# Layer norms of two expert stages done per batch inside the attentions, on GpSimd

## The diff under test

- The layer norms before both expert stages leave the end of the attentions. As soon as a batch's output and statistics are there, GpSimd computes 1/sqrt of the variance for that batch alone (an integer first guess and three Newton steps, each a small operation that waits for the one before) and scales the rows. LX and the router products RL of batch b-2 are put among the steps of batch b.
- Layer 0's 1/norm for the cosine router comes from the variance, by another such chain on GpSimd, in place of a sum of squares on VectorE.
- The router products put tokens on the output rows at once (the activations are the stationary operand), so the transposes of the logits (step R on TensorE) fall away.
- Layer 0's experts go over the first four batches with all eight experts and then over the last four, where before they went expert by expert. Gates of the first half are computed during batch 6 of the attention, those of the second half after the second hidden step.
- The weights of layer 0's experts are loaded during batch 5 of the attention and split during batches 6 and 7; their tiles lie differently in SBUF for that.

```diff
+            if b >= 2:
+                order += {3: [("LX", s, b - 2)], 6: [("RL", layer, b - 2)]}.get(u, [])
             if b + 2 < B:
                 transposes, keys, values = context(n + 2)
                 order += {1: transposes, 3: keys, 10: values}.get(u, [])
             if u == 8 and b + 1 < B:
                 order.append(("MT", n + 1))
+            if layer == 0 and b >= 6:
+                order += {4: [("V", 2 * b - 12)], 7: [("V", 2 * b - 11)]}.get(u, [])
+            if layer == 0 and b == 6 and u == 9:
+                order += [("R", 0, 0), ("G", 0, 0)]
         order += [("PV", n, v) for v in range(UNITS - 3, UNITS)] + [("OE", n)]
-    order += [("O1", n0 + B - 1), ("O2", n0 + B - 1), ("O3", n0 + B - 1)]
+    last = n0 + B - 1
+    order += [("O1", last), ("LX", s, B - 2), ("O2", last), ("RL", layer, B - 2), ("O3", last)]
     return order
 def norm_order(s):
-    order = [("LS", s)] + [("LX", s, b) for b in range(B)]
-    if s % 2:
-        order = order[:6] + [("RL", s // 2, 0)] + order[6:] + [("RL", s // 2, 1)]
-    return order
+    return [("LS", s)] + [("LX", s, b) for b in range(B)]
...
-    order = [("V", 0), ("R", 0), ("G", 0)] + [("V", c) for c in range(1, 4)]
-    steps = [(e, half) for e in range(E) for half in range(2)]
+    steps = [(e, half) for half in range(2) for e in range(E)]
+    order = []
     for i, (e, half) in enumerate(steps):
         order.append(("H0", e, half))
         if i >= 1:
             pe, ph = steps[i - 1]
             order += [("Y0", pe, ph * 4 + j) for j in range(4)]
         order.append(("HS", e, half))
-        if i == 1:
-            order += [("GT", 0, 0), ("GT", 0, 1)]
-        if 2 <= i < 2 + B:
-            order.append(("GB", 0, i - 2))
+        order += {0: [("LX", 1, B - 1)], 1: [("RL", 0, B - 1), ("R", 0, 1), ("G", 0, 1), ("GT", 0, 0)],
+                  9: [("GT", 0, 1)]}.get(i, [])
+        if 2 <= i < 6 or 10 <= i < 14:
+            order.append(("GB", 0, i - 2 if i < 6 else i - 6))
...
-    order = [("R", 1), ("G", 1), ("PS",), ("BB",)]
+    order = [("LX", 3, B - 1), ("RL", 1, B - 1), ("R", 1, 0), ("G", 1, 0), ("PS",), ("BB",)]
...
-            elif s == ("LS", 1):
-                sp.wait_ge(attn_done, 1)
+            elif s == ("ST", 5, 8):
+                sp.wait_ge(qm_ready, B)
                 sp.dma_start(e0_raw[:, 0].rearrange("p e (k h) -> p (e k) h", k=2),
...
+        def scale(ins):
+            scale_count[0] += 1
+            ins.then_inc(scale_step, 1)
+            pool.wait_ge(scale_step, scale_count[0])
+        scale_count = [0]
+        def inverse_root(v, y, t):
+            scale(pool.tensor_scalar(y.bitcast(I32), v.bitcast(I32), -0.5, 1597463007.0, ALU.mult, ALU.add))
+            for _ in range(3):
+                scale(pool.tensor_scalar(t, v, y, y, ALU.mult, ALU.mult))
+                scale(pool.tensor_scalar(t, t, -0.5, 1.5, ALU.mult, ALU.add))
+                scale(pool.tensor_tensor(y, y, t, ALU.mult))
+        def norm_rows(l, b):
+            s = 2 * l + 1
+            pool.wait_ge(stats_ready, B * l + b + 1)
+            v, y, t = (rs[:, i, b:b + 1] for i in range(3))
+            scale(pool.tensor_scalar(v, mv[:, b, 1:2], LN_EPS, None, ALU.add))
+            inverse_root(v, y, t)
+            if l == 1 and b == 0:
+                pool.wait_ge(qs_loaded, 4 * 16 * 12)
+            if l == 0 and b >= 3:
+                pool.wait_ge(product, job[("LX", s, b - 3)] + 1)
+            dst = xna[:, b, 0:D] if l else xn[:, b % 3]
+            pool.tensor_scalar(dst, xres[:, b], mv[:, b, 0:1], y, ALU.subtract, ALU.mult).then_inc(xn_ready, 1)
+            if l == 0:
+                v, z, t = (cs[:, i, b:b + 1] for i in range(3))
+                scale(pool.tensor_scalar(t, mv[:, b, 1:2], y, y, ALU.mult, ALU.mult))
+                scale(pool.tensor_scalar(v, t, float(D), 1e-24, ALU.mult, ALU.max))
+                inverse_root(v, z, t)
+                pool.tensor_copy(v, z).then_inc(scales_ready, 1)
         for l in range(2):
             n0 = l * B
             if l == 1:
                 if l == 1:
                     mask_row(n)
             max_rows(n0)
-            for n in range(n0 + 2, n0 + B):
-                masked_queries(n)
-                max_rows(n - 1)
+            for b in range(B - 2):
+                masked_queries(n0 + b + 2)
+                max_rows(n0 + b + 1)
+                if b >= 1:
+                    norm_rows(l, b - 1)
                 if l == 1:
-                    mask_row(n)
+                    mask_row(n0 + b + 2)
             max_rows(n0 + B - 1)
+            for b in range(B - 3, B):
+                norm_rows(l, b)
...
         def router_products(s):
             dst = begin(s)
-            _, l, half = s
-            done(("LX", 2 * l + 1, 4 * half + 3))
+            _, l, b = s
+            done(("LX", 2 * l + 1, b))
             done(("PC", 0))
             cols = slice(0, 16) if l == 0 else slice(16, 24)
-            wide = 16 if l == 0 else 8
-            split_matmul(dst[0:wide, 0:HALF], [(both(rtw, A, k, cols),
-                                                both(xT, A, k, slice(half * HALF, half * HALF + HALF)))
-                                               for k in range(DT)]).then_inc(product, 1)
-        def router(s):
-            dst = begin(s)
-            l = s[1]
-            done(("RL", l, 1))
-            wide = 16 if l == 0 else 8
-            for b in range(B):
-                ins = pe.transpose(dst[0:S, 16 * b:16 * b + wide], gT[0:wide, b * S:(b + 1) * S], ident[0:wide, 0:wide])
-            ins.then_inc(product, 1)
+            split_matmul(dst[0:S, 0:16 if l == 0 else 8],
+                         [(both(xT, A, k, slice(b * S, b * S + S)), both(rtw, A, k, cols)) for k in range(DT)])\
+                .then_inc(product, 1)
...
         def hidden0(s):
             _, e, half = s
-            i = 2 * e + half
+            i = E * half + e
             if i >= 3:
                 pe.wait_ge(h_act, i - 2)
             pe.wait_ge(v_split, e // 2 + 1)
+            done(("LX", 1, 4 * half + 3))
...
         def experts0_high(s):
             c = s[1]
             act.wait_ge(loaded_e0, 32)
-            act.activation(e0[0][:, :, 2 * c:2 * c + 2], e0_raw[:, :, 2 * c:2 * c + 2], ACT.Copy).then_inc(v_high, 1)
+            if c >= 2:
+                act.wait_ge(st_ready, UNITS * (c + 4))
+            act.activation(e0_hi[:, c], e0_raw[:, :, 2 * c:2 * c + 2], ACT.Copy).then_inc(v_high, 1)
         def router_exp(s):
-            if s[1] == 0:
-                square_root((rs[:, 0], rs[:, 1]))
-            act.wait_ge(shifted, s[1] + 1)
-            act.activation(gw[:, 3], gw[:, 2], ACT.Exp).then_inc(exp_gate, 1)
+            act.wait_ge(shifted, gates_no[s[1:]])
+            rows = group(s)
+            act.activation(gw[:, 3, rows], gw[:, 2, rows], ACT.Exp).then_inc(exp_gate, 1)
...
-                dst = xna[:, c, 0:D] if i == 3 else xn[:, c % 3]
-                ins = dve.tensor_scalar(dst, xres[:, c], mv[:, c, 0:1], rs[:, 1, c:c + 1], ALU.subtract, ALU.mult)
-                ins.then_inc(xn_ready, 1)
-                if i == 1:
-                    dve.wait_ge(xn_ready, B * i + c + 1)
-                    after(dve.tensor_tensor_reduce(sqj[:], xn[:, c % 3], xn[:, c % 3], 1.0, 0.0, ALU.mult, ALU.add,
-                                                   ssq[:, c:c + 1]))
-            for c in range(3) if b == 0 else (b + 2,):
+                dve.tensor_scalar(xn[:, c % 3], xres[:, c], mv[:, c, 0:1], rs[:, 1, c:c + 1], ALU.subtract, ALU.mult)\
+                    .then_inc(xn_ready, 1)
+            for c in () if i % 2 else range(3) if b == 0 else (b + 2,):
...
             after(dve.bn_stats(stats[:, b], xres[:, b]))
-            after(dve.bn_aggr(mv[:, b], stats[:, b]))
+            dve.bn_aggr(mv[:, b], stats[:, b]).then_inc(stats_ready, 1)
             if b == B - 1:
-                dve.tensor_copy(rs[:, 3], rs[:, 2]).then_inc(attn_done, 1)
+                dve.wait_ge(stats_ready, n + 1)
+                dve.tensor_copy(rs[:, 3], mv[:, :, 0]).then_inc(attn_done, 1)
...
         def router_out(s):
             src = begin(s)
-            _, l, half = s
+            _, l, b = s
             wide = 16 if l == 0 else 8
-            dve.tensor_copy(gT[0:wide, half * HALF:(half + 1) * HALF], src[0:wide, 0:HALF]).then_inc(split_done, 1)
+            dve.tensor_copy(lg[:, b, 0:wide], src[0:S, 0:wide]).then_inc(split_done, 1)
         def choices(s):
             l = s[1]
-            src = begin(s)
-            wide = 16 if l == 0 else 8
-            dve.tensor_copy(lg[:, :, 0:wide], src[0:S, 0:16 * B].rearrange("p (b c) -> p b c", b=B)[:, :, 0:wide])\
-                .then_inc(split_done, 1)
-            dve.wait_ge(split_done, job[s] + 1)
-            z, top, low, _, pick, _, pr = (gw[:, i] for i in range(7))
+            rows = group(s)
+            n = rows.stop - rows.start
+            dve.wait_ge(split_done, job["RL", l, rows.stop - 1] + 1)
```

(74 more changed lines are left out.)

8 lines of the change are left out of this document (5 added, 3 removed).

## What the kernel has to compute

```python
x = x + tanh(g_xattn[0]) * L0_xattn(layernorm(x), ctx, fside, ...)
x = x + tanh(g_ffn[0]) * L0_ffn(layernorm(x), w1, b1, w2, b2, centroids, w_route)
x = x + tanh(g_xattn[1]) * L1_xattn(layernorm(x), ctx, ctx, mask, ...)
x = x + tanh(g_ffn[1]) * L1_ffn(layernorm(x), Wr, br, W1, b1, W2, b2, W3, b3)

def L0_ffn(x, ...):
    x_norm = x / max(norm(x), 1e-12)                  # per token
    logits = x_norm @ c_norm.T + x @ w_route.T         # 8 + 8 columns for the router
    gates = softmax(keep the two largest of logits)
    h = gelu(x @ w1[e] + b1[e])                        # 256 -> 128, each expert
    return sum_e gates[:, e] * (h @ w2[e] + b2[e])     # 128 -> 256

def L1_ffn(x, ...):
    logits = x @ Wr + br
    w = softmax(two largest logits)
    return sum over the two chosen e of w * ((silu(x @ W1[e] + b1[e]) * (x @ W2[e] + b2[e])) @ W3[e] + b3[e])
```

## The kernel as it stood

| | before |
|---|---|
| median of 3 runs | 789.34 us (786.07 to 792.76) |
| profiled execution | 789.2 us, span 787.5 us, mean granted TensorE clock 0.88 |
| TensorE matmul busy in the span | 612.8 us (78%) |
| VectorE / ScalarE / GpSimd busy | 514.1 / 399.3 / 153.6 us |
| 186 to 206 us, late in layer 0's attention | TensorE 16.78 of 20 us, ScalarE 17.32, granted clock 1.00 |
| 224 to 234 us, norm of layer 0's experts | TensorE 5.89 of 10 us, VectorE 8.18, clock 0.50 |
| 234 to 256 us, router and first experts | TensorE 15.18 of 22 us, VectorE 15.96, clock 0.63 |
| 256 to 306 us, experts of layer 0 | TensorE 48.01 of 50 us, clock 1.00 |
| 346 to 490 us, attention of layer 1 | TensorE 123.20 of 144 us, VectorE 92.78, GpSimd 32.53, clock 0.93 |
| 490 to 525 us, norm and router of layer 1's experts | TensorE 11.60 of 35 us, VectorE 24.88, clock 0.54 |

### Its profile

The page is one execution under the profiler, slowest core; times in us unless marked ns, Lnnn a source line. Parts: engine busy times, 40 slices in busy tenths (PEclk is TensorE's granted clock), DMA queues, the critical chain, the costliest instruction groups (busy, mean ns, idle before and its releaser), DMA issues.

```text
span 787.5 us, 14547 instructions
## 1 busy us (share of the span) xinstructions
PE 612.8 (78%) x4619; PEld 499.1 (63%) x4619; DVE 514.1 (65%) x1373; ACT 399.3 (51%) x704; POOL 153.6 (20%) x154
## 2 busy tenths in 40 slices
PE   1647888889746995858999897500799999999994
PEld 0535777777625784627777775200688888888883
DVE  5467476777267867454777674661677877778861
ACT  1311777778825332305555556221666776666750
POOL 8222103110000000252142210146010111111111
PEclk9966899999856998768999999555899999999997
DMA  5442354332040020373454220133975552553212
GB/s 136 106 105 57 79 116 106 93 77 60 2 122 0 20 58 1 86 195 84 100 136 100 67 59 3 45 100 104 343 224 154 146 178 56 164 168 90 50 15 55
DMA packets 59279, 76.02 MB, mean 97 GB/s; under 512 B 8554, under 2 KB 53974, under 8 KB 59190
## 3 DMA queue, kind: packets, MB, share of 16 engines
q1 hardware_dynamic: 54278, 70.61, 32.5%
q0 software_dynamic: 4928, 4.49, 3.4%
HBM read 79.38 MB, written 8.72 MB: 112 GB/s over the span
## 4 chain that ended last, share of the span: by engine, by line
PE 57%; DVE 13%; issue 9%; ACT 8%; DMA 4%; POOL 3%; SPq 3%; DVEq 0%; ACTq 0%; POOLq 0%
PE bank L632 34%; PE bank L895 4%; PE bank L745 3%; PE bank L758 3%; SPq L391 3%; DVE junk L1229 3%; ACT pT L997 3%; PE bank L722 2%; POOL x_slots L604 2%; PE bank L870 2%; PE bank L879 2%; PE bank L674 1%; PE bank L767 1%; DMA qm<-nm 1%; DMA xres<-in_x_dram 1%
## 5 line engine op out<-in xcount | busy, mean ns | idle before, releaser
L1390 DVE TENSOR_TENSOR e_lo<-e_raw,e_hi 128x1024 fp32r<-128x1024 f32 x100 | 119.0, 1219 | 17.6 <-ACT e_hi L1047 17.6
L1047 ACT ACTIVATE e_hi<-e_raw 128x1024 fp32r<-128x1024 f32 x100 | 103.6, 1053 | 23.2 <-DMA e_raw<-in_L_ffn_W_dram 20.4
L722 PE MATMUL bank<-ks,qm 98*100 98x362 f32 x256 | 90.7, 396 | 9.4 <-DMA ks<-k_hi 3.1
L745 PE MATMUL bank<-qm,ks 98*128 98x200 f32 (+1 forms) x384 | 80.0, 295 | 13.1 <-DMA qm<-nm 8.0
L1002 ACT ACTIVATE pT<-bank,maskT 128x400 f32<-128x400 f32 (+1 forms) x96 | 56.3, 594 | 41.3 <-PE bank L745 40.3
L745 PEld LDWEIGHTS bank<-qm,ks 98*128 98x128 f32 (+1 forms) x384 | 63.3, 194 | 20.9 <-issue 13.1
L1229 DVE CUSTOM_DVE_ANT_0 junk<-bank,mrow 100x361 f32<-100x361 f32 x128 | 61.0, 529 | 21.7 <-PE bank L722 19.4
L612 POOL DMA_INDIRECT sums<-yo,goal x20 | 31.1, 1556 | 200.1 <-DVE yo L1463 167.2
L632 PE MATMUL bank<-e_hi,xst_hi 128*128 128x512 f32 x160 | 67.3, 421 | 3.5 <-DVE e_lo L1390 2.8
L1229 DVE CUSTOM_DVE_ANT_0 junk<-bank,fnat 100x361 f32<-100x361 f32 x128 | 60.6, 529 | 11.1 <-PE bank L722 11.1
L722 PEld LDWEIGHTS bank<-ks,qm 98*100 98x100 f32 x256 | 43.7, 181 | 32.3 <-DVE mx L1229 21.3
(11 more groups left out here) (262 smaller groups left out, 1440.8 us busy)
## 6 DMA issues: line engine op xcount, KB each, us to landing
e_raw<-in_L_ffn_W_dram SPq DMA_DIRECT2D x100, 512.0 KB
ks<-k_hi SPq DMA_DIRECT2D x128, 90.5 KB, 2.2
w<-in_L_ffn_W_dram SPq DMA_DIRECT2D x20, 512.0 KB
ks<-k_lo SPq DMA_DIRECT2D x64, 90.5 KB, 2.2
cnat<-in_ctx_dram SPq DMA_DIRECT2D x16, 256.0 KB, 2.8
qs<-q_hi SPq DMA_DIRECT2D x32, 100.0 KB, 2.2
x_slots<-w_raw SPq DMA_DIRECT2D x1, 2580.0 KB, 12.0
xs<-x_slots SPq DMA_DIRECT2D x20, 129.0 KB, 2.2
```

Of the source, the lines that this page charges most:

```text
L722: pe.matmul(bank[2 + x_ % 3][0:S, 0:NK + 1], qm[n % 3][:, h, :], ks[n % 3][:, h // 2, :], start=True, stop=True).then_inc(sn_ready, 1)
L745: ins = pe.matmul(bank[U % 2][0:KT[t], c:c + 2 * S], ks[n % 3][:, g2, 128 * t:128 * t + KT[t]], qm[n % 3][:, 2 * g2:2 * g2 + 2, :], start= ...
L1047: act.activation(e1[j % 2][0][:, c], e1_raw[:, c], ACT.Copy).then_inc(r_high, 1)
L1390: dve.tensor_tensor(e1[j % 2][1][:, c], e1_raw[:, c], e1[j % 2][0][:, c].bitcast(F32), ALU.subtract)\
```

## Measured

Run time went up by 4.0%.

The kernel is slower. Before: median 791.05 us of 4 runs (786.07 to 795.8). After: median 823.69 us of 4 runs (820.48 to 824.96). The ratio is 1.0397, with a 95% interval of 1.0347 to 1.0448.

What follows compares the result with a forecast made beforehand. Two handovers behind the attentions, each a serial chain, were taken to bound the kernel: 22 us saved in layer 0 plus 9 in layer 1, less 16 added, gives 15 us saved, 774 us, range 762 to 786.

Steps and rivals of the forecast that it cites:

- 27 us between the last statistics and the first output product of layer 0, 22 us saved: Layer 0's handover after the attention: last norm hidden, first output 5 us after the last statistics, 22 us saved.
- 15 us in layer 1, 9 us saved: Layer 1's handover from statistics to the router's transposes: only the last batch left, logit transposes gone, 9 us saved.
- GpSimd needs 4 us for a batch: The last batch's norm on GpSimd: about eleven dependent one-element operations and one row operation, 4 us in all.
- 7 us of added products in layer 0 and 4 us of weight splits: Inside layer 0's attention: transposes, router products and shared banks' waits add 7 us, expert splits 4 us on ScalarE.
- an exponential among the gelus: The exponential among the gelus: two table loads and a wait, 3 us, partly hidden.
- 7 us of added products in layer 1: Inside layer 1's attention: two transposes, six small products and shared banks' waits in each batch add 7 us.
- The way it could end slower, masked queries and maximum rows held back by GpSimd, 798 us: GpSimd's chains delay both and shared banks stall TensorE 2.5 us per batch: 40 us against 31 saved; slower, chance 0.08.

## Afterwards

### Why the prediction was wrong

The prediction was 774 us, 15 us faster, from 22 and 9 us saved behind the two attentions and 16 us of added cost inside them. The kernel took 823.7 us against 791.1. By the traces 25.9 us were saved behind the attentions and 59.1 us added inside them, 17.6 in layer 0 and 41.5 in layer 1. The step that failed is the cost inside layer 1's attention: 7 us, for TensorE's added products as work, with nothing for what waits behind GpSimd's norm in each batch.

**The main cause.** GpSimd carries out its list in order, and the change put each batch's norm ahead of layer 1's mask row for the batch after next. The norm waits for statistics that come late in a batch, then takes 4.9 us (eleven dependent operations of 0.19 to 0.34 us, 3.6 us in all, and one of 1.25 us on 100x256). The mask row, 1.13 us, comes behind it, and VectorE can't begin its next row maxima without it; TensorE's score products wait for those. VectorE idled 30.9 us for mask rows, against 2.2 us before, and TensorE 20.5 us for VectorE's row maxima. The longest of VectorE's waits, 11.3 us, holds 7.2 us in which GpSimd stood at the first norm for transfers of queries, over whose tiles' memory it writes the scaled rows. Moving the mask row ahead of the norm, one line, took the kernel from 823.7 to 803.6 us; putting only that delay into the kernel before took it from 790.4 to 811.1 us. Both ways the wait is worth about 20 us. The two are not quite the same wait: the delay that was put in had no transfer of queries in it, and five waits of 4.3 us for the mask row.

By the Trainium skill, page "PSUM — Partial Sum Buffer", section "Engine vs sequencer instructions", the queues of ScalarE, VectorE and GpSimd are strictly first in, first out. GpSimd's timeline agrees: the mask row's start at 422.94 us follows the scaled rows' start at 421.62, although nothing of the norm is needed for it.

**The second cause.** The transposes of a batch's scaled rows and its router products stand in TensorE's list two batches behind. The prediction priced them by work, 1 us a batch. In layer 1 they cost 18.5 us: with the mask row first, the attention takes 127.3 us, and 108.8 us with these products moved behind it. One batch later in the list, with the same work, it takes 116.7 us, and the kernel 790.7 us, the same as before the change. So 10.6 us went with TensorE standing at a transpose until GpSimd had scaled the rows: 9.1 us of idle time against 1.8, and matmuls that took 3.6 us less in all at a granted clock of 0.93 in place of 0.89. The longest such wait, 4.7 us, is again that of the queries' transfers, for which GpSimd waited 6.5 us in this kernel before it wrote the first batch. The 7.9 us that are left (116.7 against 108.8) are the products themselves and small waits. As work the price of 1 us was right: at a clock of 1.00 the products add 1.1 us to TensorE's busy time in a batch, and 1.6 us to the batch.

With both waits mended the kernel is as fast as before and not 15 us faster: its trace still has 28.0 us of growth in the attentions (128.6 us against 111.0 in layer 0, 116.7 against 106.3 in layer 1), against 25 us saved behind them.

Point by point:

- *27 us between the last statistics and the first output product of layer 0, 22 us saved.* The right place, size too large: the first output product starts 7.9 us after the last statistics, where 5 was forecast, and from these statistics to the end of the experts the stage fell from 88.7 to 70.9 us, 17.7 us. The prediction held the last norm to be hidden behind the first half. It was not: the transposes of batch 7 stand behind the first hidden product in TensorE's list, and TensorE waited 4.6 us there for GpSimd.
- *15 us in layer 1, 9 us saved.* Right: from the last statistics to the first scattered row it fell from 27.4 to 19.25 us, 8.2 us.
- *GpSimd needs 4 us for a batch.* Nearly right for layer 1, 4.9 us; in layer 0 a second chain for the cosine router, which the prediction left out, makes it 9.1 us, of which the rows need the first 4.9. What failed is the use made of the number: the prediction asked only for the last batch what waits behind these 4 us, not in every batch.
- *7 us of added products in layer 0 and 4 us of weight splits.* Layer 0's attention grew by 17.6 us. The second to fourth stretches from one batch's statistics to the next took 61.3 us in place of 56.2, so 1.7 us more each and not 1. The last three of the seven stretches took 11.9 us more, two thirds of the growth, at a granted clock of 0.83, 0.60 and 0.67 against 1.00, 0.75 and 0.89. The weight splits fall there: with the mask row first and the splits later the median was 3.8 us lower (799.8 against 803.6, ranges overlapping a little), and without that shift ScalarE stood 2.7 us at the first split until the weights landed. In the changed kernel itself it stood only 0.6 us. What the rest of layer 0's growth is made of was not tried, nor was the 3 us that the prediction put at an exponential among the gelus.
- *7 us of added products in layer 1.* This is the step that failed: 41.5 us, of which 20.5 go with the mask row's wait, 10.6 with the products standing too early, and 7.9 with the products themselves; 2.5 stay with the products out of the attention.
- *The way it could end slower, masked queries and maximum rows held back by GpSimd, 798 us.* The right engine and the right mechanism, with a chance of 0.08. But it named two of GpSimd's jobs that were not held back (TensorE's idle time for transferred maximum rows was 8.0 us before and 7.9 after, and no wait of an engine for masked queries is in the trace), and not the third, the mask row. Its position is in the diff: the line for the mask row stands behind the new call.

The rival that GpSimd's hundreds of small operations slow the other engines is refuted for the full batches of layer 1: with the added products moved behind the attention, GpSimd was busy for 48.8 us in it instead of 22.2, and batches took 17.9 us as before. The last two stretches of that attention were 5.4 us longer than before at a lower clock, for a reason that was not tried. The lower clock in the changed kernel's attention of layer 1 (0.79 against 0.97) goes with TensorE's idle stretches. It was not tried apart from them; putting in only the wait lowered it to 0.85.

### What to carry to other kernels

When work is moved to an idle engine, write down that engine's list in order and ask of every job behind the new one who waits for it and how soon; here a 1.13 us job that came to stand behind a wait and 4.9 us of work in each batch cost 20 us. An operation put into an in-order list costs its wait as well as its work, so it belongs where its input has been ready for some time: one batch later in the list made 11 us of difference with the same work. Take the price of a moved piece in every repetition of the loop, and ask whether the memory that it writes is free by then.

### What the runs showed of the hardware

- A GpSimd operation on 100x1 elements takes 0.19 to 0.24 us with constants as operands and 0.34 us with two per-partition operands; with the semaphore between dependent ones, eleven take 3.6 us, 0.33 us each. One on 100x256 with two per-partition operands takes 1.25 us. VectorE took 0.40 to 0.41 us for the same scaling of one batch's rows in the kernel before.
- Two opposite changes of the same wait, taken out of the changed kernel and put into the one before, gave 20.1 and 20.7 us, and the granted clock of layer 1's attention moved with them (0.79 to 0.89 and 0.97 to 0.85). TensorE's busy time in the stage grew from 92.21 to 103.46 us with the same 1074 matmuls when only the wait was added. The idle time and the slower matmuls came together, and so they were both part of what the wait cost; they were not taken apart.
